# A transformer layer kernel on one core: split parts in another order, six-term stores and wide loads for half of the batches, late constants issued later

## Chip, cores and metric

The kernel runs on 1 core of a Trainium2 chip (trn2). The metric is the device time of one execution in microseconds; the time of a kernel is the median of its runs.

## The reference

4 batches of 512 tokens, width 128, 16 heads of 8. Shortened:

```python
q, k, v = heads(hs @ Wq.T + bq), heads(hs @ Wk.T + bk), heads(hs @ Wv.T + bv)
eq, ek  = heads(hs @ Weq.T + beq), heads(hs @ Wek.T + bek)
scores  = (q @ k.T) / sqrt(8) + 0.5 * (eq @ ek.T) / sqrt(8) * exp(-0.1 * |i - j|)
attn    = softmax(scores)
mixed   = v + 0.3 * a * cos(p) * sup + 0.3 * a * sin(p) * roll(sup, 1)   # sup = v mixed per head
res     = hs + (attn @ mixed) @ Wo.T + bo
x       = layernorm(hs + layernorm(res) * ln_g + ln_b)
y       = fp8(x / s_in) @ fp8(kernel / s_k) * (s_in * s_k)               # bf16 in and out, + bias
out     = layernorm(x + y)
```

## The kernel before

**Terms.** Queries and keys are projected in fp32 and split into three bf16 parts each (high, middle, low), so that one bf16 matmul over 96 rows gives fp32-like scores: six products of parts (TERMS = 6) by 8 components by 2 kinds, the plain scores and the entangled ones with the decay. The operand with its 96 rows (48 of each kind) is a *stack*, Qst for queries and Kst for keys, one per group of 4 heads. The rows of a stack are gathered through device memory: the parts are stored into `scratch` (tiles `parts`, Rm, and Kst for the first batches, `store`, L350) and come back row by row (`load_stacks`, L366). Keys and the entangled queries have two *faces*, one for the lower and one for the upper triangle, as the decay is written as a product of two factors.

**Slots.** In memory lie three parts per face. `place` (L278) orders them low, middle, high for queries (k even) and high, middle, low for keys, so that a run of n parts of one side meets a run of n of the other. `SLOTS` (L32) gives the runs: 3, 2 and 1 terms, hence pieces of 24, 16 and 8 rows. A load of one stack is 15 DMAs (LOADS): for each run the two kinds and a plain part for keys, the two kinds for queries.

**Steps.** The main loop has 16 steps G = 4 * batch + group. A step of TensorE computes the scores of the next group (`scores`, `entangled`), and eight tiles later the transposed scores of its own (`scores_t`, L502). VectorE finds the maxima (`complete`), GpSimd splits them, TensorE turns them, VectorE copies them (`copy_maxima`, L1154) and ScalarE issues two small DMAs that put them as three more rows under the stack (`place_maxima`, L715, tile mrows). `scores_t` of a step waits for these. ScalarE takes the exponentials. The rest of a batch (output product, norms, fp8 product) is spread over the steps of the next batch (`ending`). The projections of batches 2 and 3 are pieces (`PIECES_AT`, L286): piece (b, k) is made in step 4b - 7 + k, and SP stores it in the iteration behind.

**SP.** The Sync engine issues all other DMAs in program order: constants, parts and loads 0 to 2, then one iteration per step: wait for mrows of this step, store a ready piece, issue load G + 3. `take_late` (L336) issues eight constants that the endings need: fp8 kernel, two scales, Wo, bo, ln_g, ln_b, bias. Ahead of the first iteration's load, SP also waits for the stores of batch 1 and copies a row of minus ones (`copy_ones(3)`, L432):

```python
            store_parts(1, 0)
            store_parts(1, 1)
            store_parts(1, 3)
            take_late()
```

**Readers of the late constants.** VectorE quantizes the fp8 kernel in step 1, one small operation behind each score tile. The first one waits for all eight DMAs (`quantize_kernel`, L1124):

```python
                if k == 0:
                    dve.wait_ge(in_late, 16 * NLATE)
                    klink(v.reciprocal(rs_sb[:, :], sc_sb[:, :]), False)
```

It is called from VectorE's loop with `if first and c == 1: quantize_kernel(4 * j + t)`; in tile (0, 2) `copy_maxima` comes ahead of it. GpSimd waits for the same count in step 5.

Of the kernel before, what the change touches and what calls it, by code (L numbers as in the profile page):

```python
# [13 lines left out]
B, S, D, H = 4, 512, 128, 16  # L14
CH = 8
HD = D // H
# [5 lines left out]
TERMS = 6  # L22
# [6 lines left out]


GROUPS = ()
SLOTS = ((0, 3, (0, 0)), (3, 2, (1, 0)), (5, 1, (2, 0)))  # L32
PARTS = 3
MINUS_ONES = struct.unpack("<f", bytes((0x80, 0xBF, 0x80, 0xBF)))[0]


def attention_block(nc, hs, hsT, wqk, bqk, fac_q, fac_k, wv, wv_nat, mixbd, bv_col, mixb, wap, bap,
# [3 lines left out]
    with ctx:  # L41
# [46 lines left out]
        def stack(rows, g):  # L88
            return Kst[rows, g * KW:g * KW + KW]

        def both_faces(rows, g):
            return Kst[rows, g * KW:g * KW + 2 * FACE].rearrange("p (f n) -> p f n", f=2)[:, :, 0:GH * S]
# [34 lines left out]
        at = [0]  # L127
# [113 lines left out]
            return wraw_sb.rearrange("p (c s) (u r e) -> p u s r c e", c=2, u=2, r=HD)[:, k // 2, k % 2, :, :, :]  # L241

        rows_of = scratch.rearrange("b s c f a r h n -> (b s c f a r h n)")
        rows_of = rows_of[0:2 * 2 * 3 * PARTS * HD * H * S]
        rows_of = rows_of.rearrange("(u s e t r h n) -> u s e t r h n", u=2, s=2, e=3, t=PARTS, r=HD, h=H)
        LAG = 8
        MAXIMA_AT = (0, 2)
        PE_C, DVE_C, POOL_C, ACT_C = 4, 45, 10, 5
# [4 lines left out]
        def piece(b, k):  # L253

            return 4 * b + k - 2 if b >= 2 else {(0, 0): 1, (0, 1): 2, (1, 0): 3, (1, 1): 4, (1, 3): 5}[b, k]

        def stored(n):

            total = 0
            for m in range(n, 0, -2):  # L260
                total += 16 if m < 5 or (m > 5 and (m - 6) % 4 < 2) else 32
            return total


# [4 lines left out]
        def home(n):  # L269

            return key_parts(3) if n == 5 else parts[:, n % 2, :, :, :]

        def faces(b, k):

            plain_face = 1 if b == 1 else 0
            return slice(0, 2) if k >= 2 else slice(plain_face, plain_face + 1)

        def place(k, i):  # L278

            return i if k % 2 else 2 - i  # L280

        def loaded(b):

            return 16 * LOADS * (b + 1)

        PIECES_AT = {4 * b - 7 + k: (b, k) for b in range(2, B) for k in range(4)}  # L286

# [15 lines left out]
        def hold(eng, s, value):  # L303

            if value > 0:
                eng.wait_ge(s, value)

        block = ctx.enter_context(nc.Block())
        NWEIGHTS, NBIAS, NREST, NLATE = 3, 4, 12, 8
        LOADS = 15  # L310


        @block.sync
        def _(sp):
            def take(s, dst, src):
                sp.dma_start(dst, src).then_inc(s, 16)
# [19 lines left out]
            def take_late():  # L336
                take(in_late, kern_sb[:, :], kern)
                take(in_late, sc_sb[:, 0:1], s_in.partition_broadcast(P))
                take(in_late, sc_sb[:, 1:2], s_k.partition_broadcast(P))
                take(in_late, wo_sb[:, :], wo)  # L340
                take(in_late, bo_sb[:, :], bo.partition_broadcast(P))
                take(in_late, g_sb[:, :], ln_g.partition_broadcast(P))
                take(in_late, b_sb[:, :], ln_b.partition_broadcast(P))
                take(in_late, fb_sb[:, :], fbias.partition_broadcast(P))

            def take_tokens(first, n):
                tiles = slice(first * NT, (first + n) * NT)
                take(hs_in, hs_sb[:, tiles, :], hs.rearrange("(i p) d -> p i d", p=P)[:, tiles, :])

            def store(what, b, k, s):  # L350

                if b >= 2:
                    for g in range(NG):
                        sp.wait_ge(stacks_in[g], loaded(b - 2))
                to = rows_of[b % 2, k % 2]
                for f in range(faces(b, k).start, faces(b, k).stop):
                    e = 2 if k < 2 else f if k % 2 else 1 - f
                    sp.dma_start(to[e].rearrange("t r h n -> (r h) t n"), what[:, f, :, :]).then_inc(s, 16)

            def store_parts(b, k):  # L360

                n = piece(b, k)
                hold(sp, parts_ready, n)
                store(home(n), b, k, parts_stored[n % 2])

            def load_stacks(G):  # L366

                b, g = G // NG, G % NG
                hold(sp, st_ready, 16 * (G - 3))
                last = piece(b, 3) if b else 2  # L370
                for n in (last - 1, last):
                    sp.wait_ge(parts_stored[n % 2], stored(n))
                if b == 0:
                    sp.wait_ge(early_stored[1], 32)
                if b <= 1:
                    sp.wait_ge(early_stored[0], 32 * (b + 1))
                heads = slice(GH * g, GH * g + GH)
                for side in (1, 0):
                    for first, n, position in SLOTS:
                        slots = slice(position[side], position[side] + n)  # L380
                        for kind in range(2):
                            rows = slice(KE * kind + HD * first, KE * kind + HD * (first + n))
                            if side == 0:
                                dst = Qst[rows, g, :, :, :].rearrange("p f j n -> p f (j n)")
                            else:
                                dst = both_faces(rows, g)
                            if kind == 0:
                                src = rows_of[b % 2, side, 0:2, slots, :, heads, :].rearrange("f t r h n -> (t r) f (h n)")
                            else:
                                src = rows_of[b % 2, side, 2, slots, :, heads, :].rearrange("t r h n -> (t r) (h n)")  # L390
                                src = src.unsqueeze(1).broadcast_to([HD * n, 2, GH * S])
                            sp.dma_start(dst, src).then_inc(stacks_in[g], 16)
                        if side == 1:
                            sp.dma_start(stack(rows, g)[:, PLAIN_AT:FACE].rearrange("p (h n) -> p h n", h=GH),
                                         rows_of[b % 2, 1, 2, slots, :, heads, P:S - P].rearrange("t r h n -> (t r) h n"))\
                                .then_inc(stacks_in[g], 16)

            def copy_ones(g):
                sp.dma_start(stack(slice(KR, KR + MP), g), stack(slice(KR, KR + MP), 0)).then_inc(ones_set[g], 16)
# [16 lines left out]
            store_parts(1, 0)  # L416
            store_parts(1, 1)
            store_parts(1, 3)
            take_late()

            def write_out(b):

                hold(sp, c_dve, DVE_C * b + DVE_C)
                sp.dma_start(out[b].rearrange("(t p) d -> p t d", p=P), x1[:, :, :]).then_inc(out_done, 16)

            for G in range(B * NG):
                if G + 3 < B * NG:
                    sp.wait_ge(mrows_in, 32 * (G + 1))
                if G == 0:
                    sp.wait_ge(v_mixed, 10)  # L430
                    sp.wait_ge(parts_stored[1], stored(5))
                    copy_ones(3)  # L432
                ready = PIECES_AT.get(G - 1)
                late = ready is not None and ready[1] == 2
                if ready is not None and not late:
                    store_parts(*ready)
                if G + 3 < B * NG:
                    load_stacks(G + 3)
                if late:
                    store_parts(*ready)  # L440
                if G in (2, 6):
                    take_tokens(G // NG, 1)
                if G == 10:
                    take_tokens(2, 2)
                if G >= NG and G % NG == NG - 1:
                    write_out(G // NG - 1)
# [244 lines left out]
        def _(act):  # L691
# [6 lines left out]
            def cast_hi(b, k, bank=MB):  # L698
                n = piece(b, k)
                if b >= 2:  # L700
                    hold(act, parts_stored[n % 2], stored(n - 2))
                to = home(n)[:, faces(b, k), place(k, 0), :]
                if k < 2:
                    nc.scalar.activation(to[:, 0, :], bank[:, :], ACT.Identity, bias=bqk_sb[:, k:k + 1]).then_inc(hi_ready, 1)
                else:
                    hold(act, faced_ready, n)
                    nc.scalar.activation(to, faced, ACT.Copy).then_inc(hi_ready, 1)

            def cast_mid(b, k):
                n = piece(b, k)  # L710
                hold(act, left_ready, n)
                left = faced[:, 0:1 if k < 2 else 2, :]
                nc.scalar.activation(home(n)[:, faces(b, k), place(k, 1), :], left, ACT.Copy).then_inc(mid_ready, 1)  # L713
# [627 lines left out]
```

## Time and profile before

| | before |
|---|---|
| runs, us | 412.6, 417.05, 412.28 (median 412.6) |
| profiled execution, us | 414.06 |
| its span, us | 412.3 |
| mean granted TensorE clock | 0.882 |
| busy: TensorE / weight loads | 315.0 us (76%) / 157.8 us (38%) |
| busy: VectorE / ScalarE / GpSimd | 302.6 (73%) / 193.5 (47%) / 201.5 us (49%) |
| DMA | 31509 packets, 42.50 MB, mean 103 GB/s |

The profiled execution is one more run; its span is the time between the first and the last recorded instruction. Times in rows are microseconds from the start of the span unless marked ns. PE is TensorE, PEld its weight loads, DVE VectorE, ACT ScalarE, POOL GpSimd, SP the Sync engine; a q behind the name is the queue that issues DMAs. L520 is line 520 of the kernel before.

### The profile page before, as it was taken

What the parts mean: (1) busy time and instruction counts of PE and PEld (TensorE: products, weight loads), DVE (VectorE), ACT (ScalarE), POOL (GpSimd) and SP (SyncE); (2) the same over time, 40 slices, a digit from 0 to 9 for tenths busy, and PEclk for the clock granted to TensorE, in tenths of its full rate; (3) what the DMA queues carried; (4) which work ended last, traced back from release to release, by engine and by line L of the source; (5) the groups of instructions that cost most, each with busy time, mean ns of one, the idle gap of its engine ahead of it and who ended that gap; (6) DMA issues with size and microseconds to landing.
All of it is one profiled execution on the core that took longest, in us unless ns stands there. A gap on an engine that the chain in (4) does not pass through costs nothing. (4 is left out here: it accounts for less than half of the span.)

```text
span 412.3 us, 6445 instructions
## 1 busy us (share of the span) xinstructions
PE 315.0 (76%) x2055; PEld 157.8 (38%) x2055; DVE 302.6 (73%) x853; ACT 193.5 (47%) x340; POOL 201.5 (49%) x261
## 2 busy tenths in 40 slices
PE   3926574977999988996988989859889898888200
PEld 2615231533454444442434444424344453433200
DVE  3979696684788767896979778957997879952353
ACT  1234200553665656753655666525545454667011
POOL 1467885442564767574427774623245335323221
PEclk9978555696999999998989999978999999999555
DMA  7169848676385748176947471759273600000000
GB/s 251 51 231 148 133 111 169 211 137 116 67 168 126 118 77 170 49 146 137 132 99 133 87 171 46 147 101 141 70 137 77 103 3 2 2 3 27 0 0 25
DMA packets 31509, 42.50 MB, mean 103 GB/s; under 512 B 6634, under 2 KB 24682, under 8 KB 31466
## 3 DMA queue, kind: packets, MB, share of 16 engines
q1 hardware_dynamic: 29522, 41.69, 49.8%
q10 hardware_dynamic: 1952, 0.40, 0.5%
q8 instruction: 16, 0.26, 0.3%
q14 instruction: 19, 0.15, 0.2%
HBM read 31.10 MB, written 10.49 MB: 101 GB/s over the span
## 5 line engine op out<-in xcount | busy, mean ns | idle before, releaser
L725 ACT ACTIVATE PT<-ST 128x512 f32<-128x512 f32 x248 | 141.9, 599 | 154.9 <-PE ST L525 71.9
L1150 DVE CUSTOM_DVE_ANT_0 sheet<-SB,sheet 128x512 f32<-128x512 f32 x256 | 169.2, 687 | 58.3 <-PE SB L484 32.4
L873 POOL TENSOR_TENSOR Rm<-sheet,mx 128x512 f32<-128x512 f32 x64 | 67.3, 1052 | 102.6 <-DVE mx L1150 63.6
L520 PE MATMUL ST<-id_sb,Rm 128*128 128x128 f32 x248 | 77.4, 312 | 30.7 <-DMA Qst<-mrows 17.2
L484 PE MATMUL SB<-Kst,Qst 96*128 96x256 bf16 (+1 forms) x192 | 65.2, 340 | 9.1 <-DVE mx L1150 9.1
L536 PE MATMUL CB<-PT,Vst 128*32 128x512 f32 x512 | 71.8, 634 | 0.4 <-ACT PT L725 0.4
L486 PE MATMUL SB<-Kst,Qst 96*128 96x256 bf16 (+1 forms) x192 | 63.8, 333 | 0.0
L520 PEld LDWEIGHTS ST<-id_sb,Rm 128*128 128x128 f32 x248 | 35.7, 144 | 61.2 <-ACT PT L725 32.1
L522 PE MATMUL ST<-Qst,Kst 99*128 99x384 bf16 (+2 forms) x186 | 53.7, 289 | 0.0
L525 PE MATMUL ST<-Qst,Kst 99*128 99x128 bf16 (+2 forms) x186 | 50.7, 273 | 0.0
L1140 DVE TENSOR_TENSOR sheet<-EB,fix_sb 128x512 f32<-128x512 f32 x64 | 44.0, 688 | 8.2 <-PE EB L469 2.7
L484 PEld LDWEIGHTS SB<-Kst,Qst 96*128 96x128 bf16 x192 | 19.4, 101 | 63.8 <-DVE mx L1150 42.7
L469 PE MATMUL EB<-Kst,Qst 48*128 48x128 bf16 x256 | 27.3, 232 | 3.0 <-DMA Qst<-stacks 3.0
L522 PEld LDWEIGHTS ST<-Qst,Kst 99*128 99x128 bf16 x186 | 24.6, 132 | 3.3 <-issue 0.2
L486 PEld LDWEIGHTS SB<-Kst,Qst 96*128 96x128 bf16 x192 | 20.0, 104 | 9.9 <-issue 5.9
L469 PEld LDWEIGHTS EB<-Kst,Qst 48*128 48x128 bf16 x256 | 15.4, 99 | 21.0 <-issue 21.0
L863 POOL TENSOR_TENSOR parts<-hs_sb,parts 128x512 bf16<-128x512 f32 (+1 forms) x12 | 18.6, 1552 | 8.5 <-ACT parts L713 8.5
L525 PEld LDWEIGHTS ST<-Qst,Kst 99*128 99x128 bf16 x186 | 20.4, 110 | 2.8
L1150 DVE DVE_READ_ACCUMULATOR2_ANT mx<- 128x1 f32 x256 | 21.2, 83 | 0.0
L883 POOL CAST mparts<-mx 128x16 bf16<-128x16 f32 x16 | 3.5, 220 | 34.8 <-DVE mx L1150 34.8
L900 POOL TENSOR_SCALAR ve<-mv 128x4 f32<-128x4 f32 x12 | 2.7, 228 | 33.9 <-DVE mv L1195 33.7
L577 PE MATMUL MB<-idb_sb,sheet 128*128 128x128 bf16 x16 | 1.8, 243 | 21.2 <-DVE sheet L1119 21.2
(166 smaller groups left out, 389.4 us busy)
## 6 DMA issues: line engine op xcount, KB each, us to landing
stacks<-parts SPq DMA_DIRECT2D x16, 384.0 KB, 3.0
Kst<-stacks SPq DMA_DIRECT2D x32, 192.0 KB
Qst<-stacks SPq DMA_DIRECT2D x32, 192.0 KB
Kst<-stacks SPq DMA_DIRECT2D x32, 128.0 KB
Qst<-stacks SPq DMA_DIRECT2D x32, 128.0 KB
Kst<-stacks SPq DMA_DIRECT2D x32, 64.0 KB
Qst<-stacks SPq DMA_DIRECT2D x32, 64.0 KB
stacks<-Rm SPq DMA_DIRECT2D x4, 384.0 KB, 3.6
```

What stands on the lines that cost most here:

```text
L469: e = mm(EB[:, tile], Qst[0:KE, g, f, j, tile], keys(slice(0, KE), g, face_tile(f, j, t)), start=True, stop=True)
L484: below = lambda first, n, to, step=1: mm(by_tile[:, to:to + n, :], Qst[rows, g, 0, j, tile], keys(rows, g, first, n, step), start=True, s ...
L486: above = lambda first, n, to, step=1: mm(by_tile[:, to:to + n, :], Qst[rows, g, 1, j, tile], keys(rows, g, first, n, step), start=True, s ...
L520: s = mm(bank[:, tile], Rm[:, rm_slot(b, c, j), t, :], id_sb[:, :], start=True, stop=True, is_transpose=True)
L522: s = mm(bank[:, (t + 1) * P:S], keys(slice(0, KM), g, face_tile(0, j, t)), Qst[0:KM, g, 0, j, (t + 1) * P:S], start=True, stop=True)
L525: s = mm(bank[:, 0:t * P], keys(slice(0, KM), g, face_tile(1, j, t)), Qst[0:KM, g, 1, j, 0:t * P], start=True, stop=True)
L536: m = mm(CB[32 * j:32 * j + 32, :], Vst[:, c % 2, t, j, :], PT[:, t % 2, j, :], start=(t == 0), stop=(t == NT - 1))
L725: nc.scalar.activation(PT[:, t % 2, j, :], turned_bank(b, c, 4 * t + j)[:, :], ACT.Exp).then_inc(exp_ready, 1)
L863: nc.gpsimd.tensor_tensor(own[:, :, place(k, 2), :], left, own[:, :, place(k, 1), :], ALU.subtract)\
L873: nc.gpsimd.tensor_tensor(Rm[:, rm_slot(b, c, j), :, :], scored_diag[j % 2], m, ALU.subtract).then_inc(rm_ready, 1)
L1140: v.tensor_tensor(fixed_diag, EB[:, :].rearrange("p (t n) -> p t n", t=NT), fix_sb[:, :, :], ALU.mult)\
L1150: v.tensor_tensor_reduce(out=scored(j % 2, t), in0=score_bank(4 * j + t)[:, :], in1=window(t), scale=1.0, scalar=NEG, op0=ALU.add, op1=ALU ...
```

## The change

Each side's parts lie in the order middle, high, low (`place`). Three pairs of neighbours then give the six products (`PAIRS`), so each load of batches 0 and 1 is made of pieces of 16 rows, again 15 DMAs. For batches 2 and 3 each face is stored three times, two parts each time, so that six terms lie in memory (scratch has six slots for three), and a load takes all 48 rows of a kind at once: 5 DMAs. The counts of `stored` and `loaded` follow. `take_late` moves from ahead of the loop into its first iteration, behind load 3.

```diff
--- before.py
+++ after.py
@@ -29,8 +29,7 @@
 
 
 GROUPS = ()
-SLOTS = ((0, 3, (0, 0)), (3, 2, (1, 0)), (5, 1, (2, 0)))
-PARTS = 3
+PAIRS = ((0, (0, 0)), (2, (1, 0)), (4, (0, 1)))
 MINUS_ONES = struct.unpack("<f", bytes((0x80, 0xBF, 0x80, 0xBF)))[0]
 
 
@@ -241,8 +240,8 @@
             return wraw_sb.rearrange("p (c s) (u r e) -> p u s r c e", c=2, u=2, r=HD)[:, k // 2, k % 2, :, :, :]
 
         rows_of = scratch.rearrange("b s c f a r h n -> (b s c f a r h n)")
-        rows_of = rows_of[0:2 * 2 * 3 * PARTS * HD * H * S]
-        rows_of = rows_of.rearrange("(u s e t r h n) -> u s e t r h n", u=2, s=2, e=3, t=PARTS, r=HD, h=H)
+        rows_of = rows_of[0:2 * 2 * 3 * TERMS * HD * H * S]
+        rows_of = rows_of.rearrange("(u s e t r h n) -> u s e t r h n", u=2, s=2, e=3, t=TERMS, r=HD, h=H)
         LAG = 8
         MAXIMA_AT = (0, 2)
         PE_C, DVE_C, POOL_C, ACT_C = 4, 45, 10, 5
@@ -258,7 +257,7 @@
 
             total = 0
             for m in range(n, 0, -2):
-                total += 16 if m < 5 or (m > 5 and (m - 6) % 4 < 2) else 32
+                total += (16 if m < 5 else 32) if m < 6 else (48 if (m - 6) % 4 < 2 else 96)
             return total
 
 
@@ -277,11 +276,11 @@
 
         def place(k, i):
 
-            return i if k % 2 else 2 - i
+            return (1, 0, 2)[i]
 
         def loaded(b):
 
-            return 16 * LOADS * (b + 1)
+            return 16 * (FIRST_LOADS * min(b + 1, 2) + LOADS * max(b - 1, 0))
 
         PIECES_AT = {4 * b - 7 + k: (b, k) for b in range(2, B) for k in range(4)}
 
@@ -307,7 +306,7 @@
 
         block = ctx.enter_context(nc.Block())
         NWEIGHTS, NBIAS, NREST, NLATE = 3, 4, 12, 8
-        LOADS = 15
+        FIRST_LOADS, LOADS = 15, 5
 
 
         @block.sync
@@ -355,7 +354,12 @@
                 to = rows_of[b % 2, k % 2]
                 for f in range(faces(b, k).start, faces(b, k).stop):
                     e = 2 if k < 2 else f if k % 2 else 1 - f
-                    sp.dma_start(to[e].rearrange("t r h n -> (r h) t n"), what[:, f, :, :]).then_inc(s, 16)
+                    if b < 2:
+                        sp.dma_start(to[e, 0:3].rearrange("t r h n -> (r h) t n"), what[:, f, :, :]).then_inc(s, 16)
+                        continue
+                    for first, position in PAIRS:
+                        at = position[k % 2]
+                        sp.dma_start(to[e, first:first + 2].rearrange("t r h n -> (r h) t n"), what[:, f, at:at + 2, :]).then_inc(s, 16)
 
             def store_parts(b, k):
 
@@ -375,8 +379,9 @@
                 if b <= 1:
                     sp.wait_ge(early_stored[0], 32 * (b + 1))
                 heads = slice(GH * g, GH * g + GH)
+                pairs = [(first, 2, position) for first, position in PAIRS] if b < 2 else [(0, TERMS, (0, 0))]
                 for side in (1, 0):
-                    for first, n, position in SLOTS:
+                    for first, n, position in pairs:
                         slots = slice(position[side], position[side] + n)
                         for kind in range(2):
                             rows = slice(KE * kind + HD * first, KE * kind + HD * (first + n))
@@ -416,7 +421,6 @@
             store_parts(1, 0)
             store_parts(1, 1)
             store_parts(1, 3)
-            take_late()
 
             def write_out(b):
 
@@ -438,6 +442,8 @@
                     load_stacks(G + 3)
                 if late:
                     store_parts(*ready)
+                if G == 0:
+                    take_late()
                 if G in (2, 6):
                     take_tokens(G // NG, 1)
                 if G == 10:
```

## Rows read from the trace of the kernel before

**Rows 1.** Who waited for whom: us in total, times, longest us.

```profile
PE ST L520 <- DMA Qst<-mrows: 17.2, 4, 4.9
...
PE EB L469 <- DMA Qst<-stacks: 3.0, 1, 3.0
```

**Rows 2.** TensorE in order of time: start, us, operation [idle before, releaser].

```profile
71.89 0.48 PE L520 MATMUL ST<-id_sb,Rm 128*128 128x128 f32 x1 [4.90 <-DMA Qst<-mrows]
...
94.93 0.47 PE L520 MATMUL ST<-id_sb,Rm 128*128 128x128 f32 x1 [4.59 <-DMA Qst<-mrows]
...
191.12 0.33 PE L520 MATMUL ST<-id_sb,Rm 128*128 128x128 f32 x1 [3.24 <-DMA Qst<-mrows]
...
274.63 0.48 PE L520 MATMUL ST<-id_sb,Rm 128*128 128x128 f32 x1 [4.43 <-DMA Qst<-mrows]
```

**Rows 3.** ScalarE's queue in order of time: the issues of mrows.

```profile
85.33 1.48 ACTq L718 DMA_DIRECT2D Qst<-mrows  x2
...
109.11 1.50 ACTq L718 DMA_DIRECT2D Qst<-mrows  x2
...
126.21 1.48 ACTq L718 DMA_DIRECT2D Qst<-mrows  x2
...
182.85 1.50 ACTq L718 DMA_DIRECT2D Qst<-mrows  x2
...
265.19 1.47 ACTq L718 DMA_DIRECT2D Qst<-mrows  x2
```

**Rows 4.** SP's queue in order of time, with first pieces of loads 0, 2, 3, 8, 12.

```profile
29.00 0.73 SPq L392 DMA_DIRECT2D Kst<-stacks  x2
...
60.55 0.69 SPq L399 DMA_DIRECT2D Kst<-Kst  x1
61.41 0.74 SPq L392 DMA_DIRECT2D Kst<-stacks  x2
...
76.86 0.43 SPq L316 DMA_DIRECT2D fb_sb<-in_fbias  x1
79.39 0.70 SPq L399 DMA_DIRECT2D Kst<-Kst  x1
80.27 0.73 SPq L392 DMA_DIRECT2D Kst<-stacks  x2
...
83.83 2.42 SPq L392 DMA_DIRECT2D Qst<-stacks  x6
...
176.86 0.73 SPq L392 DMA_DIRECT2D Kst<-stacks  x2
...
255.44 0.89 SPq L358 DMA_DIRECT2D stacks<-parts  x2
259.19 0.73 SPq L392 DMA_DIRECT2D Kst<-stacks  x2
```

**Rows 5.** Stretches: us, busy PE PEld DVE ACT POOL, granted clock, DMA share, GB/s.

```profile
27.00:28.00 1.00, 0.00 (x0) 0.00 (x0) 0.97 (x2) 1.00 (x2) 0.48 (x1) 0.50 0.97 345
72.00:75.00 3.00, 3.00 (x12) 1.63 (x13) 1.40 (x4) 1.56 (x3) 0.00 (x0) 0.50 0.95 311
94.00:99.00 5.00, 4.07 (x18) 1.64 (x18) 1.40 (x4) 1.77 (x3) 0.00 (x0) 0.50 0.62 125
177.50:191.00 13.50, 9.60 (x68) 4.71 (x67) 10.92 (x38) 6.17 (x11) 9.56 (x14) 1.00 0.71 129
177.50:180.00 2.50, 1.94 (x18) 1.44 (x18) 2.40 (x9) 1.15 (x2) 0.46 (x3) 1.00 0.77 172
180.00:183.50 3.50, 3.50 (x27) 1.78 (x25) 3.27 (x11) 1.69 (x3) 3.42 (x6) 1.00 0.92 121
270.50:272.50 2.00, 0.00 (x0) 0.00 (x0) 0.96 (x3) 0.11 (x1) 1.81 (x3) 1.00 0.50 102
315.00:329.50 14.50, 13.53 (x101) 6.85 (x99) 11.91 (x34) 7.68 (x15) 5.89 (x10) 1.00 0.71 117
```

**Rows 6.** What SP's queue waited for: us in total, times, longest us.

```profile
SPq L399 <- DMA stacks<-Kst: 17.9, 1, 17.9
```

**Rows 7.** VectorE in order of time, start of step 1.

```profile
82.94 0.16 DVE L1128 RECIPROCAL rs_sb<-sc_sb 128x2 f32<-128x2 f32 x1
...
84.29 0.21 DVE L1157 COPY mrows<-MB 48x128 bf16<-48x128 bf16 x1
```

## The prediction

> **What bounds the kernel now.** I read the waits of the compute engines first, then TensorE's own order of time, then the queues that issue the transfers. In the steady part no engine is the single bound: TensorE, VectorE and ScalarE hand tiles to each other in a ring, and a step (one group of four heads) takes 17.1 us where nothing disturbs it, from one issue of the maxima rows (mrows) to the next, 109.11 to 126.21 [rows 3]. What a change of transfers can reach are the moments when the ring stands. The table of waits has TensorE waiting 17.2 us for mrows in four waits, and 3.0 us once for the first stack load [rows 1]. The four stand in steps 0, 1, 6 and 10: 4.90, 4.59, 3.24 and 4.43 us [rows 2]. In each, mrows was issued by ScalarE while a stack load of SP was still in the DMA queues: issued at 85.33, 182.85 and 265.19 [rows 3], with loads issued from 80.27, 176.86 and 259.19 on [rows 4], and TensorE went on only 8.3 to 9.6 us after the issue. Without the wait it would have gone on about 5.0 us after it (90.3, 187.9, 270.2: the ends of rows 2 less their waits). So a mrows transfer costs nothing if it lands within 5 us. Behind a wait the granted clock is 0.50 for about 5 us [rows 5], 1.2 instead of 2.4 GHz, so a stall costs a little more than its length.
>
> **How long a load takes.** A load is 1.67 MB (of 192, 128 and 64 KB parts and smaller plain ones). Load 8 is alone on the queues: data from 177.5 to 191, 13.5 us, with a mean DMA share of 0.71 [rows 5]. The part after the 24-row pieces, when 16-row and 8-row pieces are under way, runs at 121 GB/s with 0.92 of the engines busy; the part of 24-row pieces at 172 GB/s with 0.77; near the end of load 12, 102 GB/s with exactly half of the engines busy [rows 5]. Two readings are possible. Either the pieces are spread unevenly over the 16 engines and the last ones wait for the fullest (the share of 0.50), or many engines at once slow each other (121 GB/s by 0.92 x 16 engines is 8.2 GB/s each, 102 by 8 engines is 12.8). Stores do not suffer: 311 GB/s over 72 to 75, 345 at 27 [rows 5].
>
> The Trainium skill has a rule for each. DMA: Bandwidth & Descriptors (Why a DMA increments its semaphore by 16 and not by 1) says that a DMA runs on the largest number of engines up to 16 that divides its outer dimensions, so 12, 16 and 8 for 24, 16 and 8 rows; even pieces would then save a quarter. SBUF — State Buffer (Door 1: The DMA port swizzle) says that four neighbouring partitions share a port of 27.2 GB/s, by which a 16-row piece has four ports and 109 GB/s. The share of 0.50 agrees with the first, the slow part with the second.
>
> For the new 16-row load I bound the data time by these rows: 13.5 x 0.71 = 9.6 us if each engine keeps its rate and all are evenly filled; 1.67 MB / 121 GB/s = 13.8 us if the rate of the 16-row stretch holds throughout. I take 12.5, nearer to the upper end, since that stretch is the same kind of piece. For the 48-row load: between 1.67 MB / 311 = 5.4 us and 13.5 us as now; I take 172 GB/s, the row of the widest pieces, 9.7 us less a little for 16 engines instead of 12: 9.3.
>
> **The change, part by part.** (1) *Part order, more scratch.* The same terms are summed in another order within one product; casts, subtractions and matmul shapes are the same: nothing.
>
> (2) *Loads 0 to 7, 16-row pieces.* Same 15 issues each, so SP still needs about 6 us per load (80.27 to 86.25) [rows 4]. Loads 0 and 1 and the store behind them now take until 60.5 (SP waits 17.9 us for that store) [rows 4, 6]; less the store's 2.5 us this is 14.0 us per load from 30.0 on (I count 1.0 us from the first issue to full flow; load 8 has 176.86 to 177.5, and is at full rate some 0.5 later). At 12.5 each the store lands 3.0 us sooner; 0.9 for the row of ones (60.55 to 61.41), and load 2 is issued from 58.4. Its data runs from 59.4 to 71.9, the four stores of batch 1 (1.57 MB at 311 GB/s, 4.9 us, and 0.4 to land, as the wait for mrows ends at 191.12 behind a load whose data ends by 191) end at 77.2, the row of ones takes 0.9, and load 3 starts at 78.1 instead of 80.27.
>
> (3) *Late constants behind load 3.* This is the largest term. They are eight DMAs, 0.33 MB, now issued up to 77.3 ahead of load 3 [rows 4]. VectorE waits for all eight before the reciprocal of the scales, which it passes at 82.94, without a wait of theirs, just before it copies the maxima of step 1 at 84.29 [rows 7]. After the change they are queued behind load 3: data of load 3 from 79.1 to 91.6, constants 1.1 us at 311 GB/s, 0.6 to land: 93.3. VectorE is in order; behind it wait the maxima copy (so mrows), the next score tiles, then TensorE, ScalarE and GpSimd: the ring stands for some 11 us from about 82. The reciprocal moves from 82.94 to 93.3, +10.4. What comes back: mrows of step 1 is issued 2.4 us later into nearly empty queues and lands in time, so the stall of 4.59 goes; the slow clock behind a stall is there either way. Gains ahead of this point (the 3.0 us wait, step 0's 4.90) are swallowed, as the reciprocal's time is set by the queues alone. Net +5.8.
>
> (4) *Six-term stores, batches 2 and 3.* 18 stores for 6 per batch, 2.36 MB more each; twelve more issues at 0.4 us. Those of parts 0, 1 and 2 lie steps ahead of their load: hidden. The pair for part 3 stands directly ahead of loads 8 and 12: issued from 255.44, load 12 at 259.19 [rows 4]. 0.77 MB more at 345 to 311 GB/s is 2.2 to 2.5 us; the four more issues hide in that. Load 12 starts at 261.7, load 8 at 179.4. No one waits for the loads themselves: they are first read at the end of their step, over 10 us behind its mrows.
>
> (5) *48-row loads, 5 issues.* SP needs 2.2 us instead of 6. With 1.0 us to the first byte and 9.3 of data load 8 ends at 189.7, load 12 at 272.0, against about 190.8 and 273.9 (the waits of rows 2 end at 191.12 and 274.63). Mrows lands with the end of the load, as now, so these stalls shrink by 1.0 and 1.7 us: -2.7, and 2.2 and 2.7 us stay. The other loads of batches 2 and 3 are in no wait now: nothing.
>
> Sum: +5.8 - 2.7 = +3.1. The profiled execution took 414.06 us (span 412.3) and would take 417.2; the median of the runs shown is 412.6, 1.5 less, so 415.7. A measurement of this kernel tells about 2% (8.3 us) from no change.
>
> The sum is steep in one number: four loads (0 to 3) stand one behind the other ahead of the reciprocal, so each microsecond of a 16-row load is worth four. At 11.7 us the change is worth nothing, from 13.8 (the 121 GB/s throughout) it costs over 2%.
>
> **Rivals.** *Even pieces are fast.* Engines keep their rate, a 16-row load takes 10 us. Then the four loads save 10 us more: reciprocal at 83.3, net of the stall -4.2; steps 6 and 10 as above: -6.9, 405.7. At 9.6, and 48-row loads at 7 us (stalls 6 and 10 gone but for 1 us, the slow clock too), -8 to -12. For it: the 0.50 share at the end of loads. Against: 8.2 GB/s per engine when all are busy. Chance 0.22.
>
> *16 rows crowd one place.* A 16-row load runs at the slowest stretch's rate or below, 14.5 us, as long as load 15 takes now (315 to 329.5) [rows 5]. Load 3 then ends 8 us later: reciprocal at 101.3, +13.8 after the stall, +11.1 in all, 423.7. It decides from 13.8 us on. By the port rule of the SBUF page named above a load would take 15.3 us, and the sum would be an estimate of 427; the trace's 121 GB/s lies between. Chance 0.13.
>
> *Wide stores cost more than 48 rows save.* If a 48-row load still takes 13.5 us, loads 8 and 12 end 2.5 us later than now, the two stalls grow by 2.5 each instead of shrinking: +10.8, 423.4. Chance 0.07.
>
> *The constants are not missed,* because their small packets overtake or SP reaches them early. SP cannot issue them before it has issued load 3, which cannot be before mrows of step 0 has landed (71.9) [rows 2]; even then 72.8 + 6 + 4 for the issues and 2 to land is 84.8, still past the reciprocal. A wait is certain, only its length is open; with that best case the sum would be -5.4. Chance 0.03.
>
> **How the numbers follow.** My case, from 410 to 421, has 0.55. The fast side has 0.25 with times from 401 to 410, the slow side 0.20 from 421 to 428. The likeliest time is 415.7; the range 405 to 424.5 leaves out 0.07 below and about 0.1 above. Faster by over 2% (under 404.3) needs the fast end of the first rival: 0.06. Slower by over 2% (over 420.9): 0.19. Within: 0.75.
>
> **What the profile would show.** The wait of VectorE ahead of the reciprocal: 9 to 14 us, released by a DMA of the constants. TensorE's wait for mrows in step 1 gone, in step 0 still there, in steps 6 and 10 down to 2 to 3 us, the sum from 17.2 to about 9. Load 3 issued at about 78. Loads 8 and 12 issued 2.5 us later relative to their steps, their data lasting 9 to 10 us at 170 to 180 GB/s. Bytes from 42.5 to 47.2 MB. The forecast fails if a 16-row load takes less than 11 or more than 13.8 us, if the stores ahead of load 3 land much earlier than 77.2, or if the ring can run on without the blocked VectorE.

## The result and the profile after

The changed kernel takes 420.54 us (median of 4 runs, 420.26 to 422.83), the kernel before 413.17 (4 runs); the ratio is 1.0158, 95% interval [1.0103, 1.0213]. It is slower by 1.6%, 7.4 us by the medians; forecast was 415.7, +3.1, in a range of 405 to 424.5. The profiled execution took 420.45 us with a span of 418.6, 6.3 more than before. In some executions the granted clock is lower and the time some per cent longer: the ratios leave these out, the medians in us do not, so that a quotient of two medians can differ from the ratio beside it by up to 0.9%, and the profiles of two experiments (16-row pieces alone, 48-row loads alone) are of such executions.

What the compute engines waited for, kernel after (us in total, times, longest us):

```profile
POOL Rm L879 <- DVE mx L1156: 85.0, 29, 15.3
...
DVE rs_sb L1134 <- DMA fb_sb<-in_fbias: 13.6, 1, 13.6
...
PE SB L492 <- DVE mx L1156: 12.0, 1, 12.0
PE ST L526 <- DMA Qst<-mrows: 11.3, 4, 5.8
```

The second row is new: VectorE waited 13.6 us, once, for the last of the late constants. The third is its shadow on TensorE, and GpSimd's longest wait of 15.3 us stands there too. TensorE's waits for mrows shrank from 17.2 [rows 1] to 11.3 us; the fourth of them, 0.26 us, stands in step 3. VectorE in order of time, kernel after:

```profile
97.03 0.17 DVE L1134 RECIPROCAL rs_sb<-sc_sb 128x2 f32<-128x2 f32 x1 [13.60 <-DMA fb_sb<-in_fbias]
...
98.39 0.21 DVE L1163 COPY mrows<-MB 48x128 bf16<-48x128 bf16 x1
```

The reciprocal that stood at 82.94 [rows 7] stands at 97.03, and the copy of the maxima follows 1.4 us behind it, as before. Ahead of it VectorE's last instruction ended at 83.4. TensorE in order of time, kernel after:

```profile
71.38 0.48 PE L526 MATMUL ST<-id_sb,Rm 128*128 128x128 f32 x1 [5.80 <-DMA Qst<-mrows]
...
97.85 0.61 PE L492 MATMUL SB<-Kst,Qst 96*128 96x512 bf16 x1 [12.02 <-DVE mx L1156]
...
200.17 0.33 PE L526 MATMUL ST<-id_sb,Rm 128*128 128x128 f32 x1 [2.61 <-DMA Qst<-mrows]
...
281.81 0.33 PE L526 MATMUL ST<-id_sb,Rm 128*128 128x128 f32 x1 [2.58 <-DMA Qst<-mrows]
```

Against [rows 2]: the wait for mrows in step 1 is gone, that in step 0 has grown from 4.90 to 5.80, those in steps 6 and 10 went from 3.24 and 4.43 to 2.61 and 2.58. SP's queue in order of time, kernel after:

```profile
28.97 0.80 SPq L397 DMA_DIRECT2D Kst<-stacks  x2
...
58.82 0.70 SPq L404 DMA_DIRECT2D Kst<-Kst  x1
59.69 0.80 SPq L397 DMA_DIRECT2D Kst<-stacks  x2
...
79.89 0.71 SPq L404 DMA_DIRECT2D Kst<-Kst  x1
80.77 0.81 SPq L397 DMA_DIRECT2D Kst<-stacks  x2
...
89.23 0.42 SPq L315 DMA_DIRECT2D kern_sb<-in_kern  x1
...
92.54 0.44 SPq L315 DMA_DIRECT2D fb_sb<-in_fbias  x1
...
189.31 0.93 SPq L397 DMA_DIRECT2D Kst<-stacks  x2
```

Load 3 starts at 80.77, no sooner than before (80.27) [rows 4]; its issues end at 89.2, and the constants are issued from there to 93. Stretches of the kernel after (load 2, load 8):

```profile
61.00:73.00 12.00, 5.25 (x23) 2.44 (x23) 6.19 (x18) 0.60 (x1) 5.38 (x9) 0.50 1.06 133
190.00:199.00 9.00, 7.33 (x49) 2.97 (x47) 8.28 (x29) 4.79 (x9) 7.46 (x9) 1.00 0.90 189
```

With 16-row pieces all engines are busy (share 1.06) and move 133 GB/s together, 8 GB/s each, 12.5 us per load. With 48-row pieces they move 189, about 9 us.

The issues of mrows by ScalarE mark the steps, and their shift against the kernel before adds up to the result: step 1 +13.3 us (98.63), step 2 +7.7 (116.82), then +1.3 in the step from 4 to 5 and 0.6 in the two before it, -0.7 in step 6, -3.0 in step 10, +1.0 in the step from 11 to 12, -0.7 behind it: +6.3 at the end.

### The profile page after: what moved, and what is told of

The parts are those of the page before. It is cut to its first block and busy times, and to the rows that moved or that the text cites. A ratio compares the mean times of both kernels' runs of the same rounds, so it can differ in the third digit from the quotient of the medians.

```text
span 418.6 us, 6389 instructions
## 1 busy us (share of the span) xinstructions
PE 319.5 (76%) x2055; PEld 158.1 (38%) x2055; DVE 301.7 (72%) x853; ACT 193.8 (46%) x340; POOL 201.4 (48%) x261
## 5 line engine op out<-in xcount | busy, mean ns | idle before, releaser
L542 PE MATMUL CB<-PT,Vst 128*32 128x512 f32 x512 | 74.0, 652 | 0.4 <-ACT PT L731 0.4
L531 PE MATMUL ST<-Qst,Kst 99*128 99x128 bf16 (+2 forms) x186 | 52.0, 280 | 0.0
L475 PEld LDWEIGHTS EB<-Kst,Qst 48*128 48x128 bf16 x256 | 15.5, 100 | 19.8 <-issue 19.8
L1156 DVE DVE_READ_ACCUMULATOR2_ANT mx<- 128x1 f32 x256 | 21.1, 83 | 0.0
```

Of the source, the lines that this page charges most:

```text
L475: e = mm(EB[:, tile], Qst[0:KE, g, f, j, tile], keys(slice(0, KE), g, face_tile(f, j, t)), start=True, stop=True)
L531: s = mm(bank[:, 0:t * P], keys(slice(0, KM), g, face_tile(1, j, t)), Qst[0:KM, g, 1, j, 0:t * P], start=True, stop=True)
L542: m = mm(CB[32 * j:32 * j + 32, :], Vst[:, c % 2, t, j, :], PT[:, t % 2, j, :], start=(t == 0), stop=(t == NT - 1))
L1156: v.tensor_tensor_reduce(out=scored(j % 2, t), in0=score_bank(4 * j + t)[:, :], in1=window(t), scale=1.0, scalar=NEG, op0=ALU.add, op1=ALU ...
```

## The experiments

Each ratio is against the kernel before, timed beside it on the same chip. The median of the kernel before went from 413.2 to 417.9 us from chip to chip, so kernels of different chips are compared by their ratios. Each row below is of one profiled execution.

**The constants back ahead of the loop.** The changed kernel with

```diff
             store_parts(1, 3)
+            take_late()
...
-                if G == 0:
-                    take_late()
```

> The changed kernel with the late constants back ahead of the loop; all else stays. Theory (the wait of VectorE for the constants is the loss): the 13.6 us wait ahead of the reciprocal is gone, the wait of TensorE for mrows in step 1 is back with 4 to 5 us, mrows of step 2 is issued at about 109 as in the kernel before, and the gains in steps 6 and 10 stay: 410 to 412 us, against 413 before. Rival (the 16-row loads are the loss): the time stays within 2 us of the changed kernel's 420.5.

Measured: 411.02 us, ratio 0.9947 [0.9903, 0.9990]. The wait is down to 0.23 us and mrows of step 2 is issued at 107.4. The loss hangs on the place of the constants. One number of the expectation missed: the wait for mrows in step 1 did not come back whole, 1.28 us instead of 4 to 5. TensorE in order of time, this experiment:

```profile
90.80 0.33 PE L525 MATMUL ST<-id_sb,Rm 128*128 128x128 f32 x1 [1.28 <-DMA Qst<-mrows]
```

Mrows was issued at 84.50 and had landed by 90.8, while load 3, issued until 90.1, was still under way.

**The constants moved and nothing else.** The kernel before with the same two edits the other way round.

> The kernel before with the late constants moved behind load 3 and nothing else. Theory: the reciprocal waits until about 96 (load 3 from 80.2, data to 94, constants and landing 2), +13 less the 4.6 of the stall that goes: +8 to +9, 421 to 422 us. Rival (the new loads make the wait): the pieces of the kernel before let the constants through sooner and the wait is below 5 us: 411 to 415 us.

Measured: 424.54 us, 1.0220 [1.0144, 1.0295], above the expected 421 to 422 on a chip where the kernel before took 415.14. By the ratio this is worse than the whole change (1.0158), though the two intervals overlap. VectorE in order of time:

```profile
97.17 0.17 DVE L1129 RECIPROCAL rs_sb<-sc_sb 128x2 f32<-128x2 f32 x1 [11.98 <-DMA fb_sb<-in_fbias]
```

The reciprocal passes at nearly the same time as in the changed kernel (97.03) though the loads are the old ones with 24, 16 and 8 rows. Two experiments below with the changed kernel's loads 0 to 3 have it at 97.92 and 99.02, so one profile tells it to some 2 us; within that the even pieces brought it no sooner and no later. Of the whole change, this part costs 9 us, and the rest gives back some.

**The reader moved instead.** The changed kernel with

```diff
-                            if first and c == 1:
+                            if first and c == 2:
                                 quantize_kernel(4 * j + t)
```

> The changed kernel with the first reader of the constants moved: VectorE quantizes the fp8 kernel in step 2 instead of step 1, the constants stay behind load 3. Theory: no wait for constants, mrows of step 1 waits behind load 3 as before (4 to 6 us); 410 to 412.5 us. Rival (the constants' transfers or their place in SP's queue cost by themselves): above 415 us.

Measured: 413.61 us, 0.9990 [0.9946, 1.0035]; the expected 410 to 412.5 was missed by 1 us, on a chip where the kernel before took 415.14. The wait for mrows in step 1 was 1.46 us, not the expected 4 to 6. No wait ahead of the reciprocal, now at 106.25. So the constants behind load 3 cost little once nobody needs them in step 1 (0.4% against the constants ahead of the loop, with intervals that overlap): the price was the wait, not the transfers.

**16-row pieces alone.** The kernel before with

```diff
-SLOTS = ((0, 3, (0, 0)), (3, 2, (1, 0)), (5, 1, (2, 0)))
+SLOTS = ((0, 2, (0, 0)), (2, 2, (1, 0)), (4, 2, (0, 1)))
...
-            return i if k % 2 else 2 - i
+            return (1, 0, 2)[i]
```

> The kernel before with 16-row pieces in the loads of all batches, three-part stores and 15 DMAs per load as before, constants early. Crowding theory (sixteen neighbouring rows slow each other, about 125 to 140 GB/s): a load takes 13 us as before, the four waits for mrows stay within 1 us of before: 412 to 415 us. Rival (evenness over the engines decides): a load takes 10 us, the waits shrink by 2 to 3 us each: 403 to 408 us.

Measured: 416.92 us, 1.0066 [1.0014, 1.0117]. Load 8 of this kernel (181 to 194):

```profile
181.00:194.00 13.00, 9.29 (x65) 4.49 (x63) 10.61 (x36) 6.17 (x11) 9.36 (x14) 1.00 1.03 131
```

The share went from 0.71 [rows 5] to 1.03 and the rate from 129 to 131 GB/s: the engines that stood idle are busy now, and the load takes as long. The time is above the expected 412 to 415. The waits for mrows summed to 19.8 us (17.2 before), and not each within 1 us of before, as expected: 5.44, 1.53, 4.75 and 4.71 us in steps 0, 1, 6 and 10, and one of 3.35 in step 2 that was not there. Evenness over the engines alone is worth nothing here.

**Six-term stores and 48-row loads alone.** The kernel before with the stores and loads of batches 2 and 3 in the new form (in runs of 3, 2 and 1 parts), all else as it was.

> The kernel before with six-term stores and 48-row loads in batches 2 and 3 alone; part order, the loads of batches 0 and 1 and the place of the constants as before. Theory: steps 0 to 5 as before, the waits in steps 6 and 10 shrink from 7.7 to about 5 us in sum, 3 to 4 us less than before: ratio 0.99. Rival (the wider stores ahead of loads 8 and 12 eat it): within 1 us of before.

Measured: 410.37 us, 0.9877 [0.9813, 0.9942]. The waits in steps 6 and 10 are 2.35 and 2.63 us. This is the one part of the change that gains by itself. The ratios of the three parts alone (1.0220, 1.0066, 0.9877) multiply to 1.016, and the whole change has 1.0158.

**48 rows in three pieces.** The changed kernel, where loads of batches 2 and 3 are 15 DMAs of 16 neighbouring rows:

```diff
-                pairs = [(first, 2, position) for first, position in PAIRS] if b < 2 else [(0, TERMS, (0, 0))]
+                pairs = [(first, 2, position if b < 2 else (first, first)) for first, position in PAIRS]
```

> The changed kernel, but loads of batches 2 and 3 fetch the 48 rows of a kind as three pieces of 16 neighbouring rows (15 DMAs, same bytes, evenly over the engines in both). Crowding theory (four engines at a time write into four neighbouring partitions and slow each other): data of load 8 takes 13 us instead of 9, the waits for mrows in steps 6 and 10 grow from 2.6 to 4 to 6 us, the time rises by 3 to 6 us over the changed kernel. Rival (only evenness over the engines counts): no change within 1.5 us.

Measured: 421.61 us, 1.0195 [1.0067, 1.0322], which can't be told from the change's 1.0158. The data slowed as the crowding theory says, the waits did not grow as it says. Load 8, and TensorE's wait in step 6:

```profile
191.00:203.00 12.00, 9.88 (x65) 4.05 (x64) 10.15 (x37) 6.27 (x12) 9.21 (x10) 0.95 1.04 137
```

```profile
200.22 0.33 PE L526 MATMUL ST<-id_sb,Rm 128*128 128x128 f32 x1 [1.86 <-DMA Qst<-mrows]
```

137 GB/s instead of 189, to 203 instead of 199; yet mrows, issued at 193.3, landed at 200.2, ahead of the load's end. The waits were 1.86 and 3.19 us (2.61 and 2.58 in the changed kernel).

**The same three pieces, spread.** As the last, but each piece goes to every third row:

```diff
-    rows = slice(KE * kind + HD * first, KE * kind + HD * (first + n))
+    rows = ... if b < 2 else slice(KE * kind + first // 2, KE * kind + KE, 3)
```

> As the one with three 16-row pieces in batches 2 and 3, but each piece goes to every third row of the stack instead of 16 neighbouring ones, for queries and keys alike (the sum over rows doesn't depend on their order). Crowding theory: data of load 8 back at 9 to 10 us, waits and time as in the changed kernel within 1.5 us. Rival (15 small DMAs are slow by their number): as the kernel with neighbouring rows, 3 to 6 us over the changed one.

Measured: 416.37 us, 1.0052 [1.0004, 1.0100]: better than both the neighbouring pieces and the 48-row loads, more than expected. Load 8:

```profile
191.00:201.00 10.00, 9.77 (x68) 4.18 (x66) 9.21 (x32) 6.62 (x12) 8.24 (x10) 1.00 0.51 148
```

The same bytes in pieces of the same size take half of the engines' time (0.51 for 10 us against 1.04 for 12): 18 GB/s per busy engine instead of 8. The waits for mrows in steps 6 and 10 are gone altogether. What sets the load's length now is SP, which issued its 15 DMAs from 189.96 to 200.6.

**Spread pieces for batches 0 and 1.** The changed kernel with `if n > 2 else` in that line, so that loads 0 to 7 are spread.

> The changed kernel with the 16-row pieces of batches 0 and 1 each spread over every third row of the stack. Crowding theory: loads 0 to 3 take about 9.5 us instead of 13, VectorE passes the reciprocal at 82 to 86 instead of 97, the wait for the constants is 3 to 6 us: 405 to 410 us. Rival (number of DMAs or evenness sets a load's time): reciprocal still at 95 to 98 and 418 to 422 us.

Measured: 412.12 us, 0.9976 [0.9919, 1.0033], above the expected 405 to 410; the reciprocal at 89.17 behind a wait of 9.18 us, against 82 to 86 and 3 to 6 expected. The two rows below are issues and their median time to landing, of the kernel after and of this one:

```profile
Kst<-stacks SPq DMA_DIRECT2D x48, 128.0 KB, 4.8
Qst<-stacks SPq DMA_DIRECT2D x48, 128.0 KB, 7.7
```

```profile
Kst<-stacks SPq DMA_DIRECT2D x48, 128.0 KB, 2.8
Qst<-stacks SPq DMA_DIRECT2D x48, 128.0 KB, 2.9
```

SP's queue, this experiment:

```profile
28.59 1.29 SPq L397 DMA_DIRECT2D Kst<-stacks  x2
29.93 0.59 SPq L399 DMA_DIRECT2D Kst<-stacks  x1
```

A spread DMA costs SP 0.6 us to issue (0.37 for 24 rows before [rows 4], 0.45 for 16 neighbours), 9.5 us for a load's 15. The expectation had the length of a load right (9.7 us from load 0 to load 1). It left out that the issues of the constants no longer hide behind a load's data: load 3 was issued from 72.08 to 82.7, the constants from there to 86.7, and the reciprocal passed 2.5 us later. The shorter times to landing are in part less queueing, as SP issues more slowly; the whole load, 10 us instead of 12, is not.

**Both causes away.** The spread loads 0 to 7, once with the constants ahead of the loop, once with the reader in step 2.

> Both causes taken away, first way: 16-row pieces of batches 0 and 1 on every third row, and the late constants issued ahead of the loop again. Theory: no wait ahead of the reciprocal, load 3 issued at about 75, waits for mrows in steps 0 and 1 below 2 us each, steps 6 and 10 at 2.5: 402 to 406 us, ratio 0.97 to 0.985. Rival (SP, at 0.6 us for each spread DMA, takes the place of the data): waits in steps 0 and 1 of 3 us and more, 408 to 411 us.

> Both causes taken away, second way: 16-row pieces of batches 0 and 1 on every third row, the constants stay behind load 3 and VectorE quantizes the fp8 kernel in step 2. Theory: no wait ahead of the reciprocal, load 3 issued at about 72: 401 to 405 us, ratio 0.97 to 0.98. Rival as for the first way: 408 us and more.

Measured: 401.11 us, 0.9688 [0.9620, 0.9755], and 399.21 us, 0.9644 [0.9576, 0.9713]. Both are a little below the times expected (402 to 406, 401 to 405). Waits for mrows in step 0 are 1.40 and 0.66 us, none in step 1. SP's issue time did not cost what the rival said (408 us and more).

**Spread pieces everywhere.** With the reader in step 2; first with six-term stores, then with the three-part stores of the kernel before.

> As the second way (constants behind load 3, fp8 kernel quantized in step 2), with 16-row pieces on every third row in all batches, fetched in batches 2 and 3 from the six-term stores. Crowding theory: the waits for mrows in steps 6 and 10, still 2 to 2.5 us with 48-row pieces, vanish: 3 to 6 us less than the second way's 0.9644 of before, ratio 0.95 to 0.957. Rival (SP's issue time of 9.5 us per load delays what is behind it): no gain, 0.963 to 0.97.

> As the one with spread 16-row pieces in all batches and the fp8 kernel quantized in step 2, but with the three-part stores of the kernel before: no six-term stores, 4.7 MB less written. Theory: the stores ahead of loads 8 and 12 land 2.5 us sooner and nothing else changes; same time within 1.5 us. Rival (six-term stores still cost something): 2 to 4 us faster.

Measured: 394.04 us, 0.9427 [0.9379, 0.9474], and 393.49 us, 0.9414 [0.9363, 0.9465]. TensorE waits for mrows once, 1.5 and 2.1 us. The gain over the expected 0.95 to 0.957 is some 1%; the two are alike, so six-term stores add nothing once pieces are spread. The last one beats both kernels, by 5.9% the one before.

## Why the prediction held, and where not

**Direction and cause: shown.** The forecast was +3.1 us and the kernel took 7.4 more: inside the range, with the right sign, and more than twice the size. The forecast put the loss on the constants behind load 3 and the gain on steps 6 and 10. Undoing the one takes 1.0158 to 0.9947, doing it alone gives 1.0220, moving the reader gives 0.9990; the wide loads alone give 0.9877.

**Step 2, the length of the 16-row loads.** Taken as 12.5 us of data: 133 GB/s over 61 to 73 is that number. What was too small lies behind the data. The 14.0 us per load taken off the old profile had the wait behind the store's last data in it (data gone by about 59.3, SP goes on at 60.55), the 12.5 had not. So SP went on at 58.82, not 57.5: 1.7 us were saved of the 3.0. Behind load 2 the same wait was counted as 0.4 us: the data of the stores of batch 1 was gone by 79, SP went on at 79.89, not 77.2, which puts load 3 at 80.77, not 78.1. I had read the landing from a load's end, and these are writes to device memory.

**Step 3, the constants.** Forecast at 93.3, +10.4; measured 97.03, +14.1: 2.7 us from the later start of load 3, 1.1 from the load and the constants themselves. What came back was 6.4 us by step 2 (14.1 less 7.7), where 4.6 was forecast. Net +7.7 for +5.8; this is the term of the sum that was mis-sized most. The even pieces gave no start on it: the reciprocal was at 97.17 with the old ones.

**Steps 4 and 5.** Load 8 began 3.1 us behind the last store issue (186.2 to 189.31), and the six stores took from 182.77, so 2.8 us more than before against 2.5 forecast. The data took 9 us for 9.3. The waits of 2.61 and 2.58 us were forecast as 2.2 and 2.7. The steps shrank by 0.7 and 3.0 us, 3.7 in sum for 2.7. In step 10 that is more than the 1.85 us of the wait, and the clock has much of the rest, which the sum left out: over the 8 us behind the wait the mean granted clock was 0.79, where it had been 0.61 behind the longer wait of the kernel before.

**What the sum did not have.** +0.6 us ahead of step 4 and -0.7 at the end, and two larger ones: +1.3 us in the step from 4 to 5 (21.2 for 19.8) and +1.0 in that from 11 to 12 (20.1 for 19.1). The first takes 19.6 us in ten of the twelve experiments and 21.1 to 21.2 in the other two (the spread loads with the constants early, and spread loads everywhere with three-part stores), the second 19.1 with 16-row pieces alone and 20.1 to 21.5 in the other eleven (20.4 with the constants moved alone, 20.2 with the wide loads alone); so neither goes with one part of the change. Their cause is open.

**A rule that held only at times.** "Mrows lands with the end of the load" fails in two profiles: 6.3 us after its issue with load 3 still under way (constants back early), 6.9 with load 8 under way (three pieces). That the pieces are even is not the reason. With 16-row pieces alone mrows was issued at 186.04 and 271.85, and TensorE went on 9.8 and 9.7 us later, past the last data of loads 8 and 12:

```profile
195.83 0.48 PE L520 MATMUL ST<-id_sb,Rm 128*128 128x128 f32 x1 [4.75 <-DMA Qst<-mrows]
...
281.56 0.48 PE L520 MATMUL ST<-id_sb,Rm 128*128 128x128 f32 x1 [4.71 <-DMA Qst<-mrows]
```

In step 1 of that same profile it took 6.5 us, in step 0 of the changed kernel, with even pieces too, 9.7. What decides is open.

**The rivals.** "Even pieces are fast" was wrong as put: even pieces of 16 neighbours run no faster (131 GB/s, share 1.03). Spread over every third row they do. "16 rows crowd one place" named the mechanism but not a loss, as the old pieces moved as little (129 GB/s). The wide stores did not eat the gain (48-row load 9 us, not 13.5), and the constants were missed for 13.6 us. The Trainium skill, SBUF — State Buffer (Door 1: The DMA port swizzle), has a map that fits, by which 16 neighbouring rows reach four ports and every third row of the first 48 reaches eight. Its 109 GB/s for four ports is below the 131 to 137 measured, but it is for one transfer, and here pieces to the rows of both kinds were under way together; so the trace agrees with the direction and does not test the figure. That ports are the place was not tested apart from the spread itself.

## What to carry to other kernels

Before a transfer is moved later, find its first reader in program order, and what is queued behind that reader on its engine: eight small constants held the whole ring for 13.6 us. And look at the rate per busy DMA engine (GB/s by 16 x share): a share of 1 at 8 GB/s each was no sign of full use here, as stores moved 345 GB/s at 0.97 [rows 5]. A destination of every third row, which leaves the sum over rows the same, took the same bytes to 18 GB/s per busy engine; it costs SP 0.15 us more per DMA.

## What the runs showed of the hardware beyond this

- One load of 1.67 MB in pieces of 16 rows: 12 to 13 us at 131 to 137 GB/s with neighbouring rows, and the engines busy only half of 10 us with every third row; a 128 KB DMA lands in 2.8 instead of 4.8 us for keys, 2.9 instead of 7.7 for queries.
- SP's time to issue one DMA depends on its shape: 0.37 us for 24 rows, 0.45 for 16 neighbours, 0.6 for 16 rows with a step of three.
- A write to device memory held SP for about 1 us and more behind its last data (gone by 57.6, 79 and 188.5; SP went on at 58.82, 79.89 and 189.31).
